# Where the input normalisation of later tiles stands among 64 attention slots

**Trace summary.** The page is one execution under the profiler, slowest core; times in us unless marked ns, Lnnn a source line. Parts: engine busy times, 40 slices in busy tenths (PEclk is TensorE's granted clock), DMA queues, the critical chain, the costliest instruction groups (busy, mean ns, idle before and its releaser), DMA issues.

```text
span 878.5 us, 37255 instructions
## 1 busy us (share of the span) xinstructions
PE 779.2 (89%) x15938; PEld 681.9 (78%) x15938; DVE 627.0 (71%) x1478; ACT 603.4 (69%) x1000; POOL 537.4 (61%) x958
## 2 busy tenths in 40 slices
PE   4899999999999899999999999999986676999960
PEld 3778788888888798889888888888875554899950
DVE  3767877888889987887787788778776566344424
ACT  3677677888888788877878887888784232466630
POOL 2335656566766686568757846765676373377770
PEclk9999999999999999999999999999998799899995
DMA  7594485621110000000000000000000010333328
GB/s 206 205 290 104 101 197 142 165 59 30 34 31 18 6 24 13 6 13 22 10 6 22 18 6 12 19 13 6 13 18 17 16 53 26 86 105 110 104 73 290
DMA packets 75923, 59.05 MB, mean 67 GB/s; under 512 B 6160, under 2 KB 68496, under 8 KB 75504
## 3 DMA queue, kind: packets, MB, share of 16 engines
q1 hardware_dynamic: 71216, 47.21, 20.0%
q0 software_dynamic: 4544, 9.45, 3.2%
HBM read 24.62 MB, written 29.92 MB: 62 GB/s over the span
## 4 chain that ended last, share of the span: by engine, by line
PE 61%; DVE 15%; ACT 12%; issue 5%; POOL 4%; DMA 2%; SPq 0%; POOLq 0%; DVEq 0%
PE ps L33 10%; PE ps L34 10%; PE ps L35 10%; PE ps L401 6%; PE ps L389 4%; PE ps L378 4%; PE ps L412 4%; POOL y_rows L1161 3%; PE ps L517 3%; PE ps L438 2%; PE ps L416 2%; DVE a_o_lo L783 2%; ACT f_h L632 2%; ACT L632 2%; ACT a_o_hi L622 2%
## 5 line engine op out<-in xcount | busy, mean ns | idle before, releaser
L1080 POOL TENSOR_TENSOR a_prob<-a_prob,a_rtotal 128x512 f32<-128x512 f32 x128 | 132.4, 1055 | 58.9 <-DVE a_rtotal L779 58.8
L783 DVE TENSOR_TENSOR a_o_lo<-ps,a_o_hi 128x1024 f16<-128x1024 f32 x64 | 78.0, 1219 | 49.9 <-ACT a_o_hi L622 49.7
L603 ACT ACTIVATE a_qT<-ps 128x1024 f32<-128x1024 f32 x64 | 66.0, 1031 | 61.8 <-PE ps L35 61.7
L613 ACT ACTIVATE a_prob<-a_prob 128x512 f32<-128x512 f32 x128 | 75.7, 623 | 41.6 <-DVE a_prob L769 41.6
L1161 POOL DMA_INDIRECT y_rows<-a_pT,a_early x78 | 74.7, 958 | 42.6 <-issue 21.9
L769 DVE TENSOR_TENSOR a_prob<-ps,a_top 128x512 f32<-128x512 f32 x128 | 82.4, 685 | 2.2
L766 DVE TENSOR_REDUCE a_top<-ps 128x16 f32<-128x1024 f32 x64 | 77.6, 1212 | 7.2 <-PE ps L378 7.2
L378 PEld LDWEIGHTS ps<-a_kT,a_qT 64*64 64x64 f32 x4096 | 73.8, 135 | 10.8 <-issue 6.7
L378 PE MATMUL ps<-a_kT,a_qT 64*64 64x64 f32 x4096 | 74.1, 218 | 5.6 <-issue 5.6
L1155 POOL DMA_INDIRECT rows<-f_pay,f_at_i x64 | 65.0, 1015 | 21.2 <-issue 15.7
L622 ACT ACTIVATE a_o_hi<-ps 128x1024 f16<-128x1024 f32 x64 | 65.7, 1026 | 17.3 <-PE ps L401 16.7
(11 more groups left out here) (220 smaller groups left out, 2813.7 us busy)
## 6 DMA issues: line engine op xcount, KB each, us to landing
rows<-a_early SPq DMA_DIRECT2D x16, 1056.0 KB, 9.8
a_early<-rows SPq DMA_DIRECT2D x39, 132.0 KB, 2.4
a_early<-in_late SPq DMA_DIRECT2D x10, 256.0 KB, 5.4
c_all<-in_ctxT SPq DMA_DIRECT2D x1, 2048.0 KB, 12.7
x_gated<-in_x SPq DMA_DIRECT2D x4, 512.0 KB, 8.0
f_pay<-f_pay SPq DMA_DIRECT2D x32, 64.0 KB, 1.8
x_all<-y_rows SPq DMA_DIRECT2D x8, 256.0 KB, 5.4
c_all<-y_rows SPq DMA_DIRECT2D x8, 256.0 KB, 6.0
```

The costliest lines, as they stand in the source:

```text
L783: nc.vector.tensor_tensor(o_lo[:].rearrange("p c b s -> p b c s"), pair[2].rearrange("p b (c s) -> p b c s", c=8), o_hi[:].rearrange("p c ...
L1080: nc.gpsimd.tensor_tensor(p, p, rtotal[:, r].unsqueeze(2).to_broadcast([P, 8, S]), ALU.mult).then_inc(prob_done, 1)
```

**Starting point.**

| | before |
|---|---|
| median of 3 runs | 879.94 us (875.46 to 882.22) |
| the profiled execution | 880.19 us, its span 878.5 us |
| first and last start of the row maximum of a slot (L766), slots 0 and 63 | 21.6 and 648.7 us |
| busy: PE, PEld, DVE, ACT, POOL | 89%, 78%, 71%, 69%, 61% of the span |
| chain that ended last: PE, DVE, ACT, issue, POOL | 61%, 15%, 12%, 5%, 4% of the span |
| last start of the input statistics' second half (L749) and of the input normalisation (L753) | 277.1 and 288.1 us |
| POOL at the input variance (L1042), waiting for L749 on DVE | 105.7 us in 29 waits |

**Reference program.**

```python
def _layernorm(x, eps=1e-05):
    m, v = mean(x), var(x)
    return (x - m) / sqrt(v + eps)

xn = _layernorm(x)                                       # the input normalisation of this study
a  = layernorm(xn + attention(xn, xn, mask, sa_*), ln1_g, ln1_b)   # "sa": self attention
a  = layernorm(a + attention(a, ctx, mask, ca_*), ln2_g, ln2_b)    # "ca": cross attention
a  = layernorm(a + gelu(a @ fc1_w + fc1_b) @ fc2_w + fc2_b, ln3_g, ln3_b)
x  = x + tanh(g_xattn) * a
m  = _layernorm(x)
# top 2 of 8 experts by sigmoid(m @ Wr.T + rb), and one shared expert, each silu(m Wg) * (m Wu) @ Wd
x  = x + tanh(g_ffn) * (shared(m) + sum over the chosen of score * expert(m))
```

**Change tried.**

`input_stats`, `input_root` and `input_norm` take a tile. The new helper gives the tile of slot n if slot n is of the sa layer, and None otherwise. Tiles 0 to 8 stay in the steps where they were. Tile 9 and the later ones are in the sa slots 10, 12, ... 54: statistics and root are now in steps 5, 7, ... 49 and the normalisation in steps 6, 8, ... 50, where they were in steps 4, 5, ... 26 and 5, 6, ... 27.

```diff
+        def first_layer_at(n):
+
+            return tile(n) if slot(n) and layer(n) == "sa" else None
...
-                if 0 <= t + 5 < SLOTS:
-                    input_stats(t + 5)
-                if 0 <= t + 4 < SLOTS:
-                    input_norm(t + 4)
+                n = first_layer_at(t + 5)
+                if n is not None:
+                    input_stats(n)
+                n = first_layer_at(t + 4)
+                if n is not None:
+                    input_norm(n)
...
             for t in STEPS:
-                if 0 <= t + 5 < SLOTS:
-                    input_root(t + 5)
+                n = first_layer_at(t + 5)
+                if n is not None:
+                    input_root(n)
```

**Forecast.** The prediction took TensorE as the bound in the 64 slots, with no work removed; its terms -1.5 - 1.0 + 0.5 = -2.0 us gave 878.0 us, range 874.0 to 881.5 us.

**After the run.** The edit hardly moved the run time (-0.49%).

The kernel after takes 874.02 us (median of 19 runs, 868.93 to 878.74) against 878.86 us of the kernel before (median of 19 runs, 874.43 to 883.61). The ratio is 0.9951 with a 95% interval of 0.9933 to 0.9968: about 4.3 us faster (the two medians alone are 4.8 us apart), by a margin that is small but clear of the scatter. The profiled execution of the kernel after has a span of 870.5 us.

The account below looks back on a forecast made before the run.

Parts of the forecast that it names:

- The term of the later steps: Steps 28 to 50: 12 tiles of moved work on VectorE, only the routing steps tight, costing 0.5 us.
- The strongest way to the other side: Later routing steps and GpSimd's queue held up to step 49 make TensorE wait, nothing gained early: 883 us.
- The term of 250 to 300 us: Around 250 to 300 us, three or four steps lose 0.3 to 0.5 us each on VectorE: 1 us back.
- The term of the steps in which ca weights are split: Steps 4, 6 and 8: without step 6's input root other work runs earlier, saving 1.5 us of TensorE's 4.0 us idle.

**Why the prediction was right or wrong.**

The prediction was 878.0 us, 2 us below before, and the measured gain is 4.3 us (ratio 0.9951, interval 0.9933 to 0.9968; 874.02 us against 878.86 us). The direction held. The time lies in the range of 874.0 to 881.5 us by 0.02 us only, so that is luck as much as merit: the sum was half of what came, since one of its three terms had the wrong sign. Below, a step is timed from the row maximum of its slot (one per step, on VectorE) to the next, and the low half is VectorE's last operation on the attention output, for which the next row maximum and TensorE wait.

**The main cause.** What repeats from profile to profile is mostly collisions avoided: VectorE operations that ran stretched beside a GpSimd operation and no longer do. The largest such piece is in the steps in which VectorE places a batch of tiles among the experts. In steps 35 and 43 GpSimd's product of the probabilities used to start 0.33 us behind VectorE's reciprocals of the sums; VectorE's one-hot product (which picks each token's place at its expert) then ran beside it and took 0.82 us. With the input root moved into these steps, GpSimd is held up, its product starts 0.82 us behind, the one-hot product takes 0.22 us, a later VectorE operation takes 0.35 instead of 0.61 us, and the steps shrink from 11.55 and 11.65 to 10.75 and 10.83 us: 1.6 us together. It is shown from both sides. The kernel before with only dummy waits and operations in GpSimd's queue made the two steps 10.76 and 10.88 us (its whole time, 0.9979 of before, has an interval that just reaches 1.0000). In the kernel after with the root put behind the product, the one-hot product was back at 0.82 us and the steps at 11.60 and 11.53 us, of which 0.5 us each is the collision (ratio 0.9973 to the kernel before, interval 0.9950 to 0.9997). With longer dummy work, step 51, which the change doesn't touch, fell from 11.54 to 10.82 us.

**The term of the later steps, +0.5 us: the step that failed.** It counted the moved work (12 tiles' norms, and in fact 11 tiles' statistics) as VectorE time added to tight routing steps, and took GpSimd's standing at the input root for a cost. VectorE's added time was absorbed (from the row maximum to the reciprocals it is 6.70 and 6.80 us before, 6.69 and 6.77 us after in steps 35 and 43), and the standing was the gain: the two steps gave -1.6 us. The strongest way to the other side (883 us; its own term, twice 2.0 us, gives 883.9 us on 879.94 us), TensorE waiting longer for the low half of the attention output in these steps, went the opposite way: that wait fell from 3.2 to 1.1 us in steps 28 to 50, and from 7.9 to 5.3 us over the whole span.

**The term of 250 to 300 us, -1.0 us.** The place and the sign were right, the size was too small and the way mostly another: steps 26 and 27 gave -1.54 us (11.28 and 11.69 to 10.56 and 10.87 us). The kernel before with only tile 31's input work moved two steps later made them 10.56 and 10.61 us, so they do follow from the relief. But removed work is a small part of it. In step 26 of that kernel the missing statistics bring the routing's last operations forward by 0.07 us; that three of these are shorter, as GpSimd no longer runs its queue beside them, gives 0.66 us. In step 27 the time up to the reciprocals stayed (5.71 and 5.70 us), and the norm behind them took 0.25 instead of 1.07 us, as it now starts ahead of GpSimd's product and not 0.05 us inside it. The prediction priced the instructions that move and not what their neighbours lose by running beside GpSimd.

**The term of the steps in which ca weights are split, -1.5 us.** The mechanism it named is there: GpSimd's product of step 6, which waited behind an input root, started 9.6 us behind the row maximum in the four kernels with that root and 6.5 to 7.0 us behind it in the three without. What it is worth is not settled. Steps 0 to 8 are 1.9 us shorter in the pair of profiles, but the four kernels that left them alone differ by 2.1 us there (85.01 to 87.11 us); the kernel after and that with its root behind the product, 84.35 and 84.34 us, are 0.7 us below the shortest of them and 2.8 us below the longest. The kernel before with its input work taken out of steps 4, 6 and 8 alone had 85.38 us there and 1.0004 of the time, interval 0.9981 to 1.0028, which neither shows nor excludes a gain. Step 7 repeats best: 10.20, 10.19 and 9.62 us in the three kernels without the root in step 6, against 10.47 to 10.90 us in the four with it.

**The rest.** Steps 20 and 22 are 8.85 and 8.84 us in the kernel after, with the root in front of the product or behind it, and 9.03 to 9.10 us in the five other kernels: 0.19 us each, where statistics left the step. Step 44 is 8.85 us in the same two kernels and 9.20 us in the five others, -0.35 us that wasn't explained. With steps 26, 27, 35 and 43 this makes 3.9 us, and step 7 comes on top, so the 4.3 us are near the sum of what repeats. The other differences of the two profiles, 0.9 us ahead of the first slot and 1.3 us behind the last, lie where the change does nothing; they are taken for scatter.

The Trainium skill bears on the main cause: "SBUF — State Buffer", in the section "Who interferes with whom", says that VectorE's second pair of SBUF ports is the one GpSimd uses, that it is taken as an exclusive lock for a whole instruction, and that VectorE needs it in its two-port modes and when an operation has two SBUF inputs, whereas with one such input and outside these modes it doesn't contend. This case's traces agree for the one-hot product and the sum behind it: beside GpSimd's product the first (two SBUF inputs) went from 0.22 to 0.82 us and ended with the half of GpSimd's product in which it had started, while the second (one input) stayed at 0.22 us. The conversion and the norm, with one tensor input each, are stretched as well (0.17 to 0.66 us and more, 0.25 to 1.07 us); no run here shows in which mode they ran. That the stretch comes from running beside GpSimd is shown by when it starts; that the ports are the reason was not tested.

**What to carry to other kernels.**

Where VectorE sets the pace of a step, look for the same instruction with two durations in the trace (0.22 and 0.82 us here), see what GpSimd runs beside the long ones, and ask which of the two could start a few tenths of a microsecond later. A change that moves a wait in GpSimd's queue also moves GpSimd's long operations against VectorE's short ones, so price what they meet and not only the work that moves; such a gain is fragile, as one small operation more or less in the queue was worth 0.75 us of a step (11.57 against 10.82 us in step 51). For effects of half a per cent, compare step by step from a marker that runs once per step: most steps from step 9 on agree within 0.1 us between executions, where whole runs scatter by over 1%. Compare several kernels that leave a step alone, as the first nine steps differed by up to 2.1 us among such kernels.

**What the runs showed that was not expected.**

- Adding dummy work to GpSimd's queue, and nothing else, made steps 7 to 8% shorter (11.55 to 10.76 us in step 35, and 11.54 to 10.62 us in step 59).
- Very small operations pay the full price: the conversion of 128x8 numbers takes 0.17 us alone and up to 1.05 us beside GpSimd's product, and the norm of 128x128 takes 0.25 us or 1.07 us.
- GpSimd's wait at the input root cuts both ways. Steps 35 and 43 gained as it came into them and made the product late; step 26 gained as it went and let the queue run out ahead of VectorE's routing (0.66 us).
- With tile 31's norm in step 27, the next norm starts 0.39 instead of 0.17 us behind the start of the reciprocals, in four kernels of seven and always the same. No semaphore that the trace shows explains it.
